# The first stage of an attention and expert kernel rebuilt: second norm from the first one's moments, logits from the first norm's turned tiles

## The diff under test

- The second norm's moments are no longer taken from the data. Its variance is computed from the first norm's: the first variance times the first reciprocal deviation squared, plus 1e-5, and its mean is taken as zero. One GpSimd instruction raises all 32 to -0.5.
- `xn2` is written by GpSimd, one multiplication of each batch of 8 tiles, behind its part in the split of q and k.
- The logits come from the turned tiles of the first norm, times a gate matrix that holds gamma; each row's second factor and the part of beta are put on when the logits are read. The turned tiles of `xn2` and their evictions go.
- VectorE applies the first norm to batches 1 and 2, ScalarE to batches 0 and 3 (before: ScalarE to all four).
- The routing steps begin at slot -8 instead of before slot -14 and from slot 1 on.
- SyncE issues the maxima of round 0 ahead of the bias rows, features and values of the third head group.

The diff, without declarations and unchanged lines:

```diff
@@ -249,16 +249,17 @@
         a_pieces = []
+        a_pieces += [("x", 0, c) for c in range(2)]
         for b in range(B):
-            a_pieces += [("x", b, c) for c in range(2)] + [("norm2", b - 1, c) for c in range(2) if b > 0]
             a_pieces += [(what, b, c) for c in range(2) for what in ("q", "k")]
-            a_pieces += [("norm2", b, c) for c in range(2) if b == B - 1]
-            a_pieces += [("v", b, c) for c in range(2)] + [("logits", n, 0) for n in (b - 1, b) if 0 <= n < b or n == B - 1]
+            if b + 1 < B:
+                a_pieces += [("x", b + 1, c) for c in range(2)]
+            a_pieces += [("v", b, c) for c in range(2)] + [("logits", b, 0)]
         a_fills = [piece for piece in a_pieces if piece[0] not in ("v", "logits")]
...
-        norms_before = {("x", 0): (0, 1), ("q", 0): (2,), ("q", 1): (3,)}
+        norms_before = {("x", 0): 0, ("x", 1): 3}
@@ -459,10 +463,6 @@
                 sp.wait_ge(v_stored[b % VT], 16 * (b // VT + 1))
-            load_bias_rows(slice(2, 4), rows_in)
-            load_features(0, 2)
-            load_values(0, 2)
-
             def load_maxima(b, hg, qh):
@@ -489,6 +489,9 @@
             load_maxima(0, 0, 0)
+            load_bias_rows(slice(2, 4), rows_in)
+            load_features(0, 2)
+            load_values(0, 2)
             sp.dma_start(w1_sb[:].rearrange("p (e h) -> p e h", e=E),
@@ -551,12 +554,17 @@
                                             ALU.subtract).then_inc(split, 1)
-                if 2 * B - 2 + b < 2 * B:
-                    power_of(2 * B - 2 + b)
                 pool.wait_ge(v_read, 2 * b + 2)
...
                                v_tiles[b % VT].rearrange("p (g c) -> p g c", g=HG)).then_inc(v_stored[b % VT], 16)
-            pool.wait_ge(logit_ps, B)
+            pool.wait_ge(var2_step, 3)
+            rstd2 = rstd[:, B:].rearrange("p b t -> p (b t)")
+            nc.gpsimd.tensor_tensor(rstd2, rstd2, power[:], ALU.pow).then_inc(rstd2_ready, 1)
+            pool.wait_ge(rstd2_ready, 1)
+            for b in range(B):
+                pool.wait_ge(xn_ready[b], 1)
+                nc.gpsimd.tensor_tensor(xn2_3[:, b * KT:(b + 1) * KT], xn3[:, b * KT:(b + 1) * KT],
+                                        rstd[:, B + b].unsqueeze(2).broadcast_to(wide), ALU.mult).then_inc(norm2_ready, 1)
             nc.gpsimd.memset(picked[:], 0.0).then_inc(pool_set, 1)
@@ -620,28 +628,23 @@
-                act.wait_ge(shift_ready, b + 1)
+                act.wait_ge(shift_ready, 1 if b == 0 else 2)
                 for t, x_tile in enumerate(norm_tiles(xn, b)):
                     last = nc.scalar.activation(x_tile, x_tile, ACT.Identity, bias=shift[:, b, t:t + 1], scale=rstd[:, b, t:t + 1])
-                last.then_inc(xn_ready, 1)
+                last.then_inc(xn_ready[b], 1)
...
                 if c == 0:
-                    for i in norms_before.get((what, b), ()):
-                        norm_apply(i)
+                    if (what, b) in norms_before:
+                        norm_apply(norms_before[what, b])
                 if n == a_place["q", 0, 0]:
...
                     if b >= 2 and c == 0:
-                        act.wait_ge(v_ps, 2 * (b - 2) + 2)
+                        act.wait_ge(logit_ps, b - 1)
                     nc.scalar.activation(xnT[b % 2][:, cols], src, ACT.Identity).then_inc(a_read, 1)
-                elif what == "norm2":
-                    if b >= 2 and c == 0:
-                        act.wait_ge(logit_ps, b - 1)
-                    nc.scalar.activation(xn2T[b % 2][:, cols], src, ACT.Identity, bias=bias_cols[:, rows + 4:rows + 5],
-                                         scale=bias_cols[:, rows + 3:rows + 4]).then_inc(a_read, 1)
                 else:
@@ -739,12 +739,21 @@
-                b = i - B
                 dve.wait_ge(rstd_ready, i + 1)
-                for t, (dst, src) in enumerate(zip(norm_tiles(xn2, b), norm_tiles(xn, b))):
-                    last = nc.vector.tensor_scalar(dst, src, moments[:, i, t, 0:1], rstd[:, i, t:t + 1],
+                for t, x_tile in enumerate(norm_tiles(xn, i)):
+                    last = nc.vector.tensor_scalar(x_tile, x_tile, moments[:, i, t, 0:1], rstd[:, i, t:t + 1],
                                                    ALU.subtract, ALU.mult)
-                last.then_inc(norm2_ready, 1)
+                last.then_inc(xn_ready[i], 1)
+
+            def second_variance():
+
+                dve.wait_ge(rstd_ready, B)
+                second = rstd[:, B:]
+                nc.vector.tensor_tensor(second, moments[:, 0:B, :, 1], rstd[:, 0:B], ALU.mult).then_inc(var2_step, 1)
+                dve.wait_ge(var2_step, 1)
+                nc.vector.tensor_tensor(second, second, rstd[:, 0:B], ALU.mult).then_inc(var2_step, 1)
+                dve.wait_ge(var2_step, 2)
+                nc.vector.tensor_scalar(second, second, EPS, None, ALU.add).then_inc(var2_step, 1)
@@ -780,29 +788,28 @@
-            late = (2 * B - 2, 2 * B - 1)
-            for i in range(2 * B - 2):
-                norm_sums(i)
-                if 0 < i <= B:
-                    norm_shift(i - 1)
-                elif i > B:
-                    norm_apply(i - 1)
-                if i == 1:
-                    dve.wait_ge(bias_turned, 1)
-                    nc.vector.tensor_copy(bias_cols[:], ps[:, LOGIT_BANK, 0:E * CH + 5]).then_inc(bias_step, 1)
-                    dve.wait_ge(bias_step, 1)
-                    nc.vector.tensor_scalar(bq_scaled[:], bias_cols[:, E * CH:E * CH + 1], HD ** -0.5, None,
-                                            ALU.mult).then_inc(bias_step, 1)
-                    nc.vector.tensor_copy(ident16[:], ident[:])
-            norm_apply(2 * B - 3)
+            norm_sums(0)
+            norm_sums(1)
+            norm_shift(0)
+            dve.wait_ge(bias_turned, 1)
+            nc.vector.tensor_copy(bias_cols[:], ps[:, LOGIT_BANK, 0:E * CH + 5]).then_inc(bias_step, 1)
+            dve.wait_ge(bias_step, 1)
+            nc.vector.tensor_scalar(bq_scaled[:], bias_cols[:, E * CH:E * CH + 1], HD ** -0.5, None,
+                                    ALU.mult).then_inc(bias_step, 1)
+            nc.vector.tensor_copy(ident16[:], ident[:])
+            norm_sums(2)
+            norm_apply(1)
+            norm_sums(3)
+            norm_shift(3)
+            norm_apply(2)
+            second_variance()
+            dve.wait_ge(late_in, 16 * 13)
+            nc.vector.tensor_scalar(gate_folded[:], gate_sb[:], bias_cols[:, E * CH + 3:E * CH + 4], None,
+                                    ALU.mult).then_inc(folded, 1)
             for b in range(B):
                 split(b)
-                if 2 * B - 3 + b in late:
-                    norm_apply(2 * B - 3 + b)
                 for half in range(2):
                     values(b, half)
-                if 2 * B - 2 + b in late:
-                    norm_sums(2 * B - 2 + b)
@@ -830,10 +837,15 @@
                 dve.wait_ge(logit_ps, B)
-                yield from link(v.tensor_copy(logits, ps[:, LOGIT_BANK, 0:T * E]))
+                dve.wait_ge(rstd2_ready, 1)
+                dve.wait_ge(v_stored[2], 16)
+                rstd2 = rstd[:, B:].rearrange("p b t -> p (b t)")
+                yield from link(tt(by_e(logits), by_e(ps[:, LOGIT_BANK, 0:T * E]), over_e(rstd2), ALU.mult))
+                beta_part = ps[:, LOGIT_BANK, T * E:(T + 1) * E].unsqueeze(1).broadcast_to([P, T, E])
+                yield from link(tt(by_e(logits), by_e(logits), beta_part, ALU.add))
                 yield from link(reduce(small[0], by_e(logits), AX.X, ALU.max))
                 tt(by_e(logits), by_e(logits), over_e(small[0]), ALU.subtract).then_inc(shifted, 1)
-                for _ in range(ROUTE_EXP_AT + 4):
+                for _ in range(ROUTE_EXP_AT + 3 - (ROUTE_FROM + 3)):
                     yield
@@ -964,7 +976,7 @@
                     score_max(u_at["unit", slot, i], (slot + LEAD) // KT, qt, h)
-                    if i == 0 and 0 < slot < BATCH_SLOTS:
+                    if i == 0 and ROUTE_FROM <= slot < BATCH_SLOTS:
                         next(router, None)
@@ -1044,12 +1055,12 @@
                     if b == 0:
-                        pe.wait_ge(bias_step, 1)
-                        pe.wait_ge(late_in, 16 * 13)
-                    pe.wait_ge(a_read, a_place["norm2", b, 1] + 1)
+                        pe.wait_ge(folded, 1)
+                        mm(ps[:, LOGIT_BANK, T * E:(T + 1) * E], bias_cols[:, rows - 1:rows].broadcast_to([P, P]), gate_sb[:],
+                           start=True, stop=True)
                     for j in range(KT):
                         at = (b * KT + j) * E
-                        i = mm(ps[:, LOGIT_BANK, at:at + E], xn2T[b % 2][:, j * P:(j + 1) * P], gate_sb[:], start=True, stop=True)
+                        i = mm(ps[:, LOGIT_BANK, at:at + E], xnT[b % 2][:, j * P:(j + 1) * P], gate_folded[:], start=True, stop=True)
                     i.then_inc(logit_ps, 1)
@@ -1071,11 +1082,10 @@
```

(28 more changed lines are left out.)

## The computation

```python
xn = _layernorm(x, axis=-1)                 # (x - mean) / sqrt(var + 1e-5)
# attention of xn: 16 heads, scores + slope * -|q - k|, softmax, values, Wout, bout
s = _L0_attn_ref(xn, Wqkv, bqkv, Wout, bout)
# expert branch, inside it:
residual = xn
mu = mean(xn); var = mean((xn - mu) ** 2)
xn2 = (xn - mu) * rsqrt(var + 1e-5) * gamma + beta
probs = softmax(xn2 @ gate_w)               # 8 experts, the top 2 are kept
w, idx = top_k(probs, 2); w = w / sum(w)
h = gelu(xn2 @ w1[e] + b1[e]); out_e = h @ w2[e] + b2[e]
output = sum(w * out_e) + residual
x + s * silu(output)
```

## The kernel as it stood

| what | before |
| --- | --- |
| median of 3 runs | 990.19 us (988.15 to 991.05) |
| the profiled execution | 988.07 us, span 986.2 us |
| busy share: TensorE, VectorE, ScalarE, GpSimd | 89%, 81%, 69%, 24% |
| mean granted TensorE clock | 0.963 |
| first matmul of slot -14 | 70.3 us |
| last issue of a q or k store | 79.56 us |
| first matmul on the maxima of round 0 | 111.79 us |

### One profiled run, no edit

The page is one execution under the profiler, slowest core; times in us unless marked ns, Lnnn a source line. Parts: engine busy times, 40 slices in busy tenths (PEclk is TensorE's granted clock), DMA queues, the critical chain, the costliest instruction groups (busy, mean ns, idle before and its releaser), DMA issues.

```text
span 986.2 us, 24575 instructions
## 1 busy us (share of the span) xinstructions
PE 882.0 (89%) x9370; PEld 486.1 (49%) x9371; DVE 803.6 (81%) x1225; ACT 681.2 (69%) x1468; POOL 240.0 (24%) x258
## 2 busy tenths in 40 slices
PE   3789599998999999999999999989999999989886
PEld 2563244443444444444444444489999944434342
DVE  7989599999799999999999899954444489998663
ACT  6730387777687787778778787855555577877863
POOL 5660000000577400000000000012222267777100
PEclk9875699999999999999999999999999999999999
DMA  9799740306334130312303031212222141111041
GB/s 180 225 313 296 196 88 4 61 17 173 122 96 114 32 61 4 61 26 38 61 3 60 4 61 26 50 47 67 64 67 64 54 96 43 35 35 43 3 130 43
DMA packets 56353, 77.99 MB, mean 79 GB/s; under 512 B 9857, under 2 KB 34982, under 8 KB 56150
## 3 DMA queue, kind: packets, MB, share of 16 engines
q1 hardware_dynamic: 47608, 54.74, 24.3%
q0 software_dynamic: 8304, 21.64, 6.7%
q10 hardware_dynamic: 346, 0.28, 0.1%
HBM read 44.12 MB, written 32.51 MB: 78 GB/s over the span
## 4 chain that ended last, share of the span: by engine, by line
PE 62%; DVE 16%; ACT 12%; DMA 4%; issue 3%; SPq 2%; POOL 0%; ACTq 0%; DVEq 0%
PE ps L1174 22%; PE ps L1128 13%; ACT work L659 11%; DVE row_max L903 8%; PE ps L1255 7%; PE ps L1264 6%; PE ps L1106 6%; PE ps L1091 3%; DVE xn L745 2%; PE ps L1152 2%; DVE stats L731 1%; DMA max_dram<-max_rows 1%; DMA k_dram<-attn 1%; SPq L450 1%; DVE w_sb L778 1%
## 5 line engine op out<-in xcount | busy, mean ns | idle before, releaser
L903 DVE TENSOR_REDUCE row_max<-ps 128x1 f32<-128x1024 f32 x512 | 606.5, 1219 | 56.5 <-PE ps L1091 28.7
L659 ACT ACTIVATE work<-ps 128x512 f32<-128x512 f32 x1024 | 530.3, 604 | 172.2 <-PE ps L1091 100.7
L1128 PE MATMUL ps<-qf,kf 63*128 63x512 bf16 (+4 forms) x1536 | 329.2, 310 | 49.4 <-ACT work L659 28.8
L1106 PE MATMUL ps<-kf,qf 60*128 60x512 bf16 (+4 forms) x1536 | 356.6, 320 | 12.5 <-DVE row_max L903 10.6
L1174 PE MATMUL ps<-work,vg 128*32 128x512 f32 x2048 | 274.6, 608 | 0.1
L1128 PEld LDWEIGHTS ps<-qf,kf 63*128 63x128 bf16 x1536 | 98.9, 94 | 287.7 <-ACT work L659 190.1
L1091 PE MATMUL ps<-ahead_sb,diag 64*128 64x64 f16 x2560 | 196.6, 191 | 0.0
L1091 PEld LDWEIGHTS ps<-ahead_sb,diag 64*128 64x128 f16 x2560 | 161.0, 96 | 41.7 <-issue 3.1
L577 POOL DMA_DIRECT2D slot_y<-slot_out x71 | 38.3, 540 | 420.1 <-DVE slot_out L1012 419.9
L1106 PEld LDWEIGHTS ps<-kf,qf 60*128 60x128 bf16 x1536 | 106.6, 95 | 51.2 <-DVE row_max L903 34.2
L704 ACT ACTIVATE work<-ps,bias_cols 128x128 f32<-128x128 f32 x284 | 81.1, 368 | 64.4 <-PE ps L1255 64.3
(11 more groups left out here) (148 smaller groups left out, 528.4 us busy)
## 6 DMA issues: line engine op xcount, KB each, us to landing
qf<-q_dram SPq DMA_DIRECT2D x64, 192.0 KB, 5.3
kf<-k_dram SPq DMA_DIRECT2D x32, 192.0 KB, 6.6
slot_x<-picked POOLq DMA_DIRECT2D x1, 4608.0 KB, 14.4
slot_in<-slot_x SPq DMA_DIRECT2D x71, 64.0 KB, 1.8
slot_y<-slot_out POOLq DMA_DIRECT2D x71, 64.0 KB, 1.8
xn<-in_L_attn_x SPq DMA_DIRECT2D x8, 512.0 KB, 6.2
vg<-v_dram SPq DMA_DIRECT2D x16, 236.0 KB, 6.9
v_dram<-work POOLq DMA_DIRECT2D x3, 944.0 KB, 8.4
```

Of the source, the lines that this page charges most:

```text
L659: nc.scalar.activation(probs[:, slot % 2, h], ps[:, t % T_BANKS, :], ACT.Exp).then_inc(exp_done, 1)
L903: reduce(row_max[:, r % 2, h, qt % QT:qt % QT + 1], ps[:, pair(u):pair(u) + 2, :].rearrange("p b q -> p (b q)"), AX.X, ALU.max).then_inc(s ...
L1106: i = mm(bank[:, a - first:z - first], q[:, BEFORE if past else AFTER, :], kf[rows, hg, h // 2, a:z], start=n == 0, stop=n == len(parts_of ...
L1128: i = mm(bank[:, a - first:z - first], keys, qf[rows, hg, h // 2, AFTER if past else BEFORE, a:z], start=n == 0, stop=n == len(parts_of) - ...
```

## Timing with the edit

Run time went down by 0.95%.

The changed kernel takes 980.74 us, median of 4 runs (978.21 to 982.52), against 990.62 us (988.15 to 992.24) for the kernel before: ratio 0.9905, interval 0.9888 to 0.9923. The forecast was 973.5 us with a range of 966 to 981. The direction is as forecast, the gain is about 60% of the one forecast, and the median stands at the upper edge of the range.

A forecast was written before the change was run, and what follows sets the result against it. VectorE was taken to bound the first stage up to 60 us, then the transfer queue; 16 us from the earlier slot -1, 2 us from routing, 1.5 us back: 990.2 - 16.5 = 973.7, predicted 973.5 us, range 966 to 981.

The forecast's parts named there:

- the first stage ends 16 us sooner: Before the first slots: slot -1, where TensorE has the first maxima back, starts at about 95.5 us instead of 111.8.
- an early start of the routing gives 2 us: Eight routing steps leave the VectorE-bound slots behind slot -1; 2 us gained, by estimate.
- the loads issued behind the first maxima, and GpSimd's share of the work, give back 1.5 us: Features and 4 MB of expert weights crowd round 1's maxima, GpSimd's multiplications slow VectorE a little; together 1.5 us lost.
- its strongest way to no gain: VectorE waits for GpSimd's power at slot -8, round 1's maxima wait at slot 8; all 16 us and more lost: 992 us.
- The forecast's own 6.5 MB: Transfers that round 1's maxima would wait behind at slot 8, in the case that ends at 992 us.
- The reading that the stores bound their own end: Transfers full from 40 us on: the first batch's stores, about 3.5 us earlier, move the last landing only from 91.3 to about 88.
- The feared wait of VectorE at slot -8 for GpSimd's power: At slot -8, VectorE would wait for GpSimd's power; part of the no-gain case of 992 us, no size of its own.
- up to 0.9 us: First stage: price read for one norm application on VectorE, which loses half of the 32.

## Afterwards

### Why the prediction had the direction and not the size

The prediction had four steps: the first stage ends 16 us sooner; an early start of the routing gives 2 us; the loads issued behind the first maxima, and GpSimd's share of the work, give back 1.5 us; the rest of the kernel is unchanged. It summed to -16.5 us, which makes 973.7, and forecast 973.5. The measured medians are 990.62 and 980.74.

**The main cause of the shortfall** is a wait for the second set of maxima. TensorE needs the row maxima of the scores by rounds, and each round's set goes to DRAM and back before its slots. In the changed kernel their write of 12 KB to DRAM (48 x 128 values of bfloat16) took 12.8 us instead of 3.0, because 4 MB of expert weights, and the features ahead of them, had been issued 6 to 16 us before it on the same queue. TensorE waited 10.2 us for the maxima, against 0.8 before. With the weights alone moved behind these maxima the kernel took 974.1 us, and with them behind the third set, where no other load follows, 970.3 us. So without the wait the gain is larger than the one forecast. The prediction did name this wait, as its strongest way to no gain, but put only 1.5 us for it and for GpSimd in the sum. That term is the step that failed: between the writes of the second and the third set the changed kernel lost 11.7 us. What would have shown it is arithmetic on the rows at hand: the loads start at about the same point as the slots, TensorE's next maxima are written about 13 us later (111.8 to 125.0 in the kernel before), and 11.0 us had been read for maxima queued behind the features alone, without 4 MB of weights. The forecast's own 6.5 MB at the 204 GB/s that the kernel before moved with its DMA share at 1.00 would take 32 us by estimate, 19 us longer than those 13; the measured write took 12.8.

That the median still stands within the range is in part luck: the first stage gave 3.3 us more than forecast, and this covers a third of the 10 us that the wait was undersized by.

**The first stage.** Forecast: slot -1, where TensorE first needs the maxima back from DRAM, at 95.5 us. Measured: 92.2, against 111.8 before. TensorE reached the first unit of maxima at 58.1 us (forecast 60, before 70.3), the last store landed at 85.9 (forecast 88, before 91.3), and the write of the first maxima took 1.4 us (forecast 2.5). The mechanism held and each term was a little small. The reading that the stores bound their own end held too: the units began 12.2 us earlier, the last store landed only 5.4 us earlier, and the DMA share between 40 and 60 us stood at full before and after (1.00 and 1.04).

**GpSimd and the routing.** The feared wait of VectorE at slot -8 for GpSimd's power did not come: the instruction ended at 66.7 us, VectorE's routing began at 75.0. The multiplications cost VectorE nothing that shows: its maxima took 1218 ns before and after, and 1.23 us each beside them. The gain of moved routing steps was forecast as 2 us; from the write of the third set of maxima to the last one before the expert stage the changed kernel gained 0.9. Whether these 0.9 us are all of the routing's gain was not measured by itself.

**The account of the profiled pair**, by the times at which the same transfers are issued: -19.6 us at slot -1; +1.6 until the second set's write is issued (the slots between them took 14.9 us instead of 13.2); +11.7 until the third set's; -0.9 until the expert stage; +0.4 to the end. Together -6.8 with rounding, and the spans differ by 6.7 (986.2 and 979.5). The 1.6 us go with TensorE's granted clock: in the 5 us that begin about 3.2 us after slot -1 it was 0.61 in the changed kernel and 0.97 in the kernel before (1.00 is 2.4 GHz, 0.50 is 1.2 GHz). In the seven traces these slots took 13.2 us where it was 0.96 or 0.97 there, 14.3 us where it was 0.72, and 14.9 to 15.3 us where it was 0.50 to 0.61. No run changed the clock by itself. The forecast had no term for it.

**Which part gives the gain.** The rebuilt arithmetic and the order of the queue were each tried alone. With the arithmetic and the old order the kernel took 983.0 us, with the order and the old arithmetic 991.0, with both 980.7, against 989.8 for the kernel before. So the arithmetic gives 7 to 10 us; the order gives 2 with it, which is not clear of noise, and nothing without it. This is not because an early first round is worth nothing: with the weights out of the way as well, the old arithmetic in the new order took 982.0.

The Trainium skill, in "DMA: Bandwidth & Descriptors", section "Queues, rings and completion order", says that SyncE's transfers all use one row of rings, and in section "Two DMAs through the same engine are not ordered" that descriptors of one queue on one engine start in order. The traces agree with transfers that start in the order of their issue: the write took 12.8 us with the weights issued ahead of it and 1.9 to 2.0 with them behind. By the Trainium skill, "DMA: Bandwidth & Descriptors", section "Queues, rings and completion order", an engine takes turns between the rows that have work. Whether maxima issued on another engine's queue would pass the weights was not tried here.

### What to carry to other kernels

When a change brings a stage forward, list what is issued behind it on the same queue and set the bytes against the time until the next small transfer that an engine waits for; a gain at the first wait can be handed to the second. Place large loads that are needed late directly behind a small urgent transfer and where no other load follows before the next one. A hole of about the same size in the next window of the profile is a sign that a wait has moved and not gone.

### What the runs showed of the hardware

An issue on SyncE can itself be held: the write of round 1's maxima occupied SyncE for 9.30 us in the changed kernel and 0.33 us with the weights moved. With the weights behind round 1's maxima it was the next features' issue that took 11.90 us, against 0.85 in the changed kernel. So what is queued ahead also delays whatever the program issues next on SyncE.

GpSimd's power of 32 columns took 5.46 us and of 8 columns 1.65 us, about 0.17 to 0.21 us for each column of 128 rows, where its multiplication of 1024 columns took 1.9 us.

VectorE's norm applications (128x128, SBUF to SBUF) were not slowed evenly beside GpSimd: single ones were held until GpSimd was through. In the changed kernel the eight of batch 1 took 2.04 us, though GpSimd's power ran for 1.66 us of them. Of the eight of batch 2 the first stood from 19.50 to 24.30 us, while GpSimd's three memsets of 128x1888 ran from 19.33 to 24.22, and the last four took 0.33 to 0.34 us each. In the kernel before, one application took 4.76 us (from 40.21) and one 4.72 us (from 54.18), while GpSimd issued a store and ran the two subtractions of its part in the split, until 44.88 and 58.81; the seven behind each took 0.33 to 0.34 us. So the "up to 0.9 us" of one application that the forecast read is the mean of many short ones and a few that were held, and not the price of the instruction.

TensorE's granted clock shows the price of the hole beyond the wait itself. In the changed kernel, by stretch (window, length, busy and instructions of PE, PEld, DVE, ACT and POOL, then the granted clock, DMA share and GB/s):

```profile
107.00:112.00 5.00, 4.87 (x64) 2.28 (x60) 4.75 (x7) 3.76 (x9) 0.00 (x0) 1.00 1.05 368
112.00:124.00 12.00, 2.89 (x36) 1.15 (x32) 3.78 (x5) 2.46 (x5) 0.00 (x0) 0.83 0.51 143
124.00:128.00 4.00, 3.72 (x32) 1.72 (x32) 2.54 (x3) 2.28 (x4) 0.00 (x0) 0.50 0.96 179
```

It stood at 1.00 (2.4 GHz) before the hole, TensorE was busy for 2.89 of the next 12 us, and the first 4 us of work behind it ran at 0.50 (1.2 GHz).
